# Another order of the preparation's jobs in a one-core decoder layer

### Which function is being tuned?

```python
x = x + attn(layernorm(x), memory, Wq, Wk, Wv, Wo, ...)
# in attn, with 8 heads of 128, 512 memory rows of width 256:
Q = layernorm(hidden, g_state, b_state) @ Wq.T
mn = layernorm(memory, g_mem, b_mem)
K = (mn @ Wk.T).reshape(N, H, hd).transpose(1, 0, 2)
V = (mn @ Wv.T).reshape(N, H, hd).transpose(1, 0, 2)
for _ in range(3):
    w = entmax15(einsum('bhsd,hnd->bhsn', xi, K) * beta)   # xi starts as Q
    xi = einsum('bhsn,hnd->bhsd', w, V)
out = heads_joined(xi) @ Wo.T
# then: x = x + (8-bit-rounded layernorm(x) @ ctx), x = x + ffn(layernorm(x))
```

### What was edited?

The list of jobs gets another order. The eight V jobs no longer follow K; Wq, quarter 0 and the two Q jobs do. V stands in groups of three, three and two behind quarters 1, 2 and 3. The jobs themselves, which engine normalises what and when, and the transfers stay; `empties` goes through the kinds in the order of the list.

```diff
         jobs += [("K", h) for h in range(H)]
-        jobs += [("V", n, g) for n in range(NC) for g in range(2)]
+        value_jobs = [("V", n, g) for n in range(NC) for g in range(2)]
         jobs += [("wq", h) for h in range(H)]
         jobs += [("z", 0, c) for c in range(DC)]
         jobs += [("Q", h) for h in range(2)]
-        jobs += [("z", q, c) for q in range(1, QUARTERS) for c in range(DC)]
+        jobs += [("z", 1, c) for c in range(DC)] + value_jobs[0:3]
+        jobs += [("z", 2, c) for c in range(DC)] + value_jobs[3:6]
+        jobs += [("z", 3, c) for c in range(DC)] + value_jobs[6:8]
         jobs += [("wo", h) for h in range(H)]
```

### Where does the old version spend its time?

How to read it: one execution, slowest core, us unless ns; L and a number is a source line. 1 busy time by engine, 2 the same in 40 slices (tenths; PEclk the granted TensorE clock), 3 DMA queues, 4 the chain that set the end, 5 groups by cost and what they waited for, 6 DMA issues and landing times. The chain is left out here.

```text
span 1725.8 us, 25687 instructions
## 1 busy us (share of the span) xinstructions
PE 1418.3 (82%) x4984; PEld 668.0 (39%) x4984; DVE 1586.9 (92%) x4697; ACT 1278.2 (74%) x2808; POOL 1113.5 (65%) x1956
## 2 busy tenths in 40 slices
PE   6788889999999999999999999988774042139998
PEld 3533334444554444454444445433341021013443
DVE  4679999999999999999999999999848989999887
ACT  2328999999998999999899999999853232435664
POOL 0048999999998999999899999999830510030000
PEclk9999999999999999999999999999887575558999
DMA  7201000000001000000100000100113003000000
GB/s 256 98 25 50 1 1 2 2 1 14 13 1 52 1 1 1 25 1 13 40 1 1 1 2 1 49 1 1 61 39 156 13 14 122 0 1 6 25 30 37
DMA packets 20966, 49.99 MB, mean 29 GB/s; under 512 B 3776, under 2 KB 6336, under 8 KB 18368
## 3 DMA queue, kind: packets, MB, share of 16 engines
q1 hardware_dynamic: 16576, 45.62, 7.1%
q10 hardware_dynamic: 4224, 2.66, 0.5%
HBM read 36.72 MB, written 11.53 MB: 28 GB/s over the span
## 5 line engine op out<-in xcount | busy, mean ns | idle before, releaser
L661 POOL TENSOR_SCALAR a_pooled<-X,a_tau 128x512 f32<-128x512 f32 x768 | 516.2, 687 | 0.1
L1060 DVE BATCH_NORM_STATS2 a_state<-a_pooled 128x6 f32<-128x512 f32 x768 | 501.4, 680 | 1.0 <-POOL a_pooled L661 1.0
L755 PE MATMUL a_score_ps<-kT,xi 128*128 128x512 f32 x768 | 397.1, 621 | 31.6 <-DVE X L1051 24.2
L766 PE MATMUL a_value_ps<-a_wT,v 128*128 128x512 f32 x768 | 360.2, 611 | 0.2 <-ACT a_wT L848 0.2
L698 PE MATMUL a_turn_ps<-a_ident,X 128*128 128x128 f32 x1536 | 246.4, 284 | 53.2 <-ACT a_wT L848 17.2
L821 ACT ACTIVATE a_summed<-X,a_ntau 128x512 f32<-128x512 f32 x384 | 274.4, 715 | 5.3 <-DVE a_ntau L980 2.1
L1056 DVE BATCH_NORM_STATS2 a_state<-a_clipped 128x6 f32<-128x512 f32 x384 | 263.0, 692 | 12.2 <-ACT a_clipped L812 12.2
L1051 DVE TENSOR_SCALAR_CACHE_REDUCE X<-a_score_ps 128x512 f32<-128x512 f32 x384 | 259.1, 675 | 14.0 <-PE a_score_ps L755 8.8
L676 POOL TENSOR_SCALAR X<-X,a_ntau 128x512 f32<-128x512 f32 x384 | 258.5, 689 | 8.5
L698 PEld LDWEIGHTS a_turn_ps<-a_ident,X 128*128 128x128 f32 x1536 | 176.3, 143 | 205.9 <-POOL X L680 73.8
L826 ACT ACTIVATE a_summed<-a_summed 128x512 f32<-128x512 f32 x384 | 239.7, 624 | 6.2
(11 more groups left out here) (200 smaller groups left out, 1856.7 us busy)
## 6 DMA issues: line engine op xcount, KB each, us to landing
raw<-in_L_ffn_W_dram SPq DMA_DIRECT2D x8, 1024.0 KB, 5.5
X<-in_x_dram SPq DMA_DIRECT2D x4, 1024.0 KB, 18.6
scratch_zT<-p_zT SPq DMA_DIRECT2D x4, 1024.0 KB, 4.4
a_zq<-scratch_zT SPq DMA_DIRECT2D x4, 1024.0 KB, 4.7
a_x<-in_x_dram SPq DMA_DIRECT2D x4, 1024.0 KB, 5.0
X<-in_ctx_dram SPq DMA_DIRECT2D x1, 4096.0 KB, 13.8
out_dram<-f_result SPq DMA_DIRECT2D x16, 256.0 KB, 2.0
scratch_x<-a_x SPq DMA_DIRECT2D x3, 1024.0 KB, 4.2
```

Source lines behind the costliest of these rows:

```text
L661: pool.tensor_scalar(pooled[:, (n + t) % POOL_RING, :], X[:, (g - j) % H, t, :], HUGE, tau[:, g % 2, j - 1, t:t + 1], ALU.min, ALU.max).th ...
L755: pe.matmul(score_ps[:, t % 2, :], xi[:, c, t * P:(t + 1) * P], kT[:, c, :], start=True, stop=True).then_inc(scores_done, 1)
L766: last = pe.matmul(value_ps[:, 0, :], v[:, n, c * HD:(c + 1) * HD], wT[:, n, :], start=n == 0, stop=n == NC - 1)
L1060: vec.bn_stats(early_stats[:, (j - 1) * QT + t, :], pooled[:, (before("pool", g) + k) % POOL_RING, :])\
```

### What were the times without the change?

| what | value |
| --- | --- |
| median of 3 runs | 1723.06 us (1720.87 to 1727.1) |
| profiled execution | 1727.66 us, span 1725.8 us |
| TensorE (PE) busy | 1418.3 us, 82% |
| VectorE (DVE) busy | 1586.9 us, 92% |
| ScalarE (ACT) busy | 1278.2 us, 74% |
| GpSimd (POOL) busy | 1113.5 us, 65% |
| store of a token quarter, issue to landing | 4.4 us |
| load of a token quarter in the attention | 4.7 us |

### What was predicted before the run?

It took the preparation, TensorE's work and waits for banks, to reach the end unhidden, since no attention overlaps it: 1723.1 + 7.5 (later attention) - 2.9 (first scores) + 0.7 (reload), about 1728.4 us, range 1724.0 to 1732.0.

### Did it help?

About level: a run takes 0.47% more time than it did.

The changed kernel took 1731.38 us (median of six runs, 1727.31 to 1733.85), the kernel before 1722.51 us: ratio 1.0047, interval 1.0037 to 1.0058, slower. Timed once more on another occasion the ratio was 1.0024, 1.0014 to 1.0034. The profiled execution took 1733.85 us, its span is 1732.0 us against 1725.8. The profiled execution of the kernel before took 1727.66 us, more than any of its six timed runs (1720.87 to 1727.1).

What follows compares the result with a forecast made beforehand.

Steps and rivals of the forecast that it cites:

- The main cause is the one named: Preparation, 38 to 57 us: VectorE normalises quarters 1 to 3, empties no banks; TensorE, done near 42, waits about 15 us.
- The size of the delay: End of the preparation: TensorE ends near 94 us, last copy near 95, against an attention start of about 87.8: 7.5 us later.
- The half clock: Query products, from about 61 us: after its idle time TensorE runs at clock 0.50, costing an estimated 3 us more.
- The strongest way to no slowdown: Clock back before the query products, reload swallowed by the attention's filling pipeline: about 1724.7 us; no chance of its own given.
- The gain at the attention's start: Attention's first scores: TensorE works until the end, so they meet full clock, 6.71 us becomes about 3.8, gaining 2.9.
- the later reload of the queries' tokens: Attention's start: the queries' reload, started later too, gives back about 0.7 us of the gain.

### Why was the prediction right, and where its sum was not?

The prediction was 1728.4 us, within 1724.0 to 1732.0, slower. The kernel was slower and its median of 1731.38 us lies in the range.

**The main cause is the one named: TensorE waits for banks while VectorE normalises the token quarters 1 to 3.** In that stretch TensorE can run eight jobs ahead, one for each PSUM bank, however long they are. Before, these were eight value products, 13.9 us of work, and 4.63 us of waiting were left. After the change they are eight Wq transposes, 3.66 us of work, and TensorE waits 8.39 us for ScalarE and 5.82 us for VectorE, 14.21 us; about 15 had been forecast, all of it put down to VectorE. ScalarE's part has the same origin: it empties none of these banks before it has taken a square root whose input VectorE's normalising hands over only at 49.26 us. The displaced products return behind the query products. With four of the eight put back the time was that of before (1727.14 against 1726.98 us, ratio 1.0001). With the changed order kept, but the banks of Wq and quarter 0 emptied ahead of the normalising, the kernel was 0.36% faster than before (1719.99 against 1726.98 us), and the attention started at 83.99 us instead of 87.13. The Trainium skill gives eight banks per partition (PSUM — Partial Sum Buffer, "Specifications (TRN2)"); the trace agrees in that TensorE stops after exactly eight jobs, 32 transposes.

**The size of the delay.** Forecast was an attention 7.5 us later (the two ends that the prediction names, about 95 and 87.8 us, give 7.2); its first scores came 7.08 us later. Between 38 us and those scores TensorE's waits grew from 4.63 + 1.10 + 1.16 + 4.35 = 11.2 us to 8.39 + 5.82 + 1.10 + 1.71 = 17.0 us. So of the 9.6 us more that it waits for banks, 3.8 us come back, since the token stores now land behind the value products. The value products' spreading is worth that much: with the products in one piece behind the query products, the attention started 3.6 us later than with the spread order. Waits that grew by 5.8 us and query products that took 2.67 us longer account for the delay to about a microsecond. Counted from TensorE's first job behind K, where the work is still the same (38.29 us before, 38.06 and 39.08 us in the two traces of the change), the attention started 7.3 us later in the first trace and 4.6 us later in the second, with the query products at full clock.

**The half clock, forecast at 3 us in the query products, was 2.67 us, and came in one of two traces.** The query products took 9.78 us at first and 7.11 us when the unchanged text of the changed kernel ran again, behind the same waits of 8.39 and 5.82 us. The granted clock was 0.50 over 58 to 66 us in the first trace. The strongest way to no slowdown, put at 1724.7 us, had the clock back before the query products and the reload of the queries' tokens swallowed. In the trace of the second occasion the clock was back, but TensorE waited 0.69 us for the reload; the kernel, timed twelve times there, was still 0.24% slower. The Trainium skill says that the number of matmuls at the low clock varies from run to run of one kernel (TensorE: Matmul & The Clock Gate, Part 1). It says so of a kernel's start; the two traces agree 60 us into the kernel, with 9.78 and 7.11 us.

**The gain at the attention's start was sized about right, but the attention gained more.** The forecast was 2.9 us from the first scores at full clock, less 0.7 us for the later reload of the queries' tokens: 2.2 us. The two parts were seen, 6.71 to 4.03 us and a wait of 0.87 us for the reload. From its first load, that of the queries' tokens, to a load late in its course, that of the second block's matrix, the attention became 2.8 us shorter in the first trace and 2.1 us in the second (1155.25 to 1152.46 and 1153.13 us). That the cause is TensorE's work just before it is borne out by one trace of the kernel before with four idle matmuls added there: 1152.64 us. In all eight traces first scores of 4.0 us go with 1152.5 to 1153.7 us, and those of 6.1 and 6.7 us with 1155.4 and 1155.3 us. Behind that second load the attention became another 0.7 and 1.3 us shorter (83.83 to 83.17 and 82.56 us). This the sum did not have, and its cause is not shown: all five other traces, among them the one with first scores of 6.1 us, have 82.6 us there. So at the end of the attention the change stood at a loss of 7.08 - 3.45 = 3.6 us, where the sum had 5.3; with the full clock in the query products it was 5.4 - 3.4 = 2.0 us. Counted from the first job behind K, the two losses are 3.9 and 1.2 us.

**What the sum left out lies in the last blocks.** From the load with which the second residual block opens (1326.21 us before, 1329.84 changed) to the end the eight traces take 397.7 to 399.6 us in five cases and 402.2 to 402.5 us in three. There the granted clock returns early or late. The changed kernel, windows 230 to 260 us behind that load:

```profile
1560.00:1570.00 10.00, 6.23 (x37) 3.54 (x37) 9.83 (x8) 7.32 (x11) 0.00 (x0) 0.50 0.00 0
1570.00:1580.00 10.00, 9.57 (x20) 2.21 (x21) 7.50 (x6) 2.22 (x5) 0.00 (x0) 0.50 0.00 0
1580.00:1590.00 10.00, 9.95 (x51) 4.14 (x52) 7.74 (x7) 7.90 (x9) 0.00 (x0) 0.91 0.01 2
```

The first two of these windows in the kernel with the banks emptied ahead of the normalising, 397.8 us:

```profile
1549.00:1559.00 10.00, 6.00 (x41) 3.21 (x41) 9.79 (x8) 7.16 (x11) 0.00 (x0) 0.77 0.00 0
1559.00:1569.00 10.00, 10.00 (x40) 3.07 (x39) 8.73 (x8) 4.36 (x6) 0.00 (x0) 0.72 0.01 2
```

In the first the clock stays at 0.50 for 20 us in which TensorE is busy for 15.8 us; in the second it is at 0.77 and 0.72. The other two traces of 402 us have 0.50 in both of these windows too, the other traces of 397.7 to 399.6 us have 0.71 to 0.84. In the first pair of traces this stretch added 2.6 us to the loss; no run changed its clock alone. Its length follows neither the order of the jobs (with half of the value products put back, at the time of before, it was 402.5 us) nor the moment at which the block begins (1328.24 us gave 402.4, 1328.39 us gave 397.7).

**What stays open.** The two timings, 1.0047 and 1.0024, barely miss each other: the change cost 8.9 us in the first and 5.2 us in the second. The traces give it 3.9 and 1.2 us up to the end of the attention, counted from the first job behind K; the rest, 4 to 5 us in either timing, was not traced run by run. The traced execution of the kernel before took 1727.66 us against a median of 1722.51, so differences to it are probably too small. That the second timing meets the sum's 5.3 us is therefore luck, since the sum had all of it ahead of the attention's end; the first, 1731.38 us, lies 0.6 us inside the range. Both traces of the changed kernel show the late clock in the last blocks. Whether the change makes that more likely, or both drew it by chance, two traces can't say.

### What carries over to other kernels?

While the engines that empty the banks are busy elsewhere, the engine that fills them gets as many jobs ahead as there are banks: put the longest jobs there, or let the emptying engines clear the next banks before their own long stretch. Judge an order of jobs together with the order in which each engine takes them, since here the same list was 0.24 to 0.47% slower or 0.36% faster than before. For an effect of a few microseconds compare milestones within the traces, because the end of the kernel carries the clock's own spread, and check that the milestone ahead of the change stands at the same time in both.

### What did the runs show of the hardware?

The granted clock did not come back at the same place when the same kernel ran again: its query products took 9.78 or 7.11 us. The spread of the times is as large as the effect studied, and on one occasion it went with the clock: of 22 runs of the kernel before, the 12 with a mean granted clock of 0.920 or less took 1726.9 to 1731.0 us, the 10 with 0.921 or more 1722.2 to 1726.6 us. On another occasion the two groups overlapped: 5 runs with 0.920 or less took 1725.6 to 1729.3 us, 18 with 0.921 or more 1720.2 to 1728.2 us.

With four matmuls of no use, 3.60 us in a stretch where TensorE had nothing to do, the first scores of the attention took 4.04 instead of 6.71 us, and the attention was 2.6 us shorter up to the load late in its course.
